# Head attention's maxima by tiles of one bank in place of two

### Which function is being tuned?

```python
scores = jnp.einsum('bhqd,bhkd->bhqk', Q, K_blk) * SCALE
M_ij = scores.max(axis=-1, keepdims=True)
m_new = jnp.maximum(m, M_ij)
corr = jnp.exp(m - m_new)
exp_scores = jnp.exp(scores - m_new)
chunk_sum = exp_scores.sum(axis=-1, keepdims=True)
l_new = chunk_sum * corr + chunk_sum
out_new = out * corr + jnp.einsum('bhqk,bhkd->bhqd', exp_scores, V_blk)
```

### What was edited?

`TILES` becomes 32 for a unit, each tile one bank: one head and 512 keys. Four banks go round in place of two pairs, in the same order of heads, halves and query tiles. Each matmul waits for its own bank and raises its own semaphore count, and VectorE reduces each bank by its own instruction. The work that VectorE does between the tiles keeps its place, in doubled counts (one place moves from after tile 8 of 32 to after tile 7, in the last unit).

```diff
-        TILES = G * QT
+        TILES = 2 * G * QT
-        max_ps = pairs[0:2]
+        max_ps = [half_of(pairs, i) for i in range(4)]
...
-                pair, q, half = s // (2 * QT), s // 2 % QT, s % 2
-                heads = slice(2 * pair, 2 * pair + 2)
+                pair, q, half, e = s // (4 * QT), s // 4 % QT, s // 2 % 2, s % 2
+                h = 2 * pair + e
                 dve.wait_ge(max_scored, unit * TILES + (s + 1))
                 if half == 0:
-                    dve.tensor_reduce(blk_max[:, u % 2, heads, q, 0], max_ps[half][:, :].rearrange("p (e k) -> p e k", e=2),
-                                      AX_X, ALU.max).then_inc(max_taken, 1)
+                    dve.tensor_reduce(blk_max[:, u % 2, h, q, 0:1], max_ps[s % 4], AX_X, ALU.max).then_inc(max_taken, 1)
                 else:
-                    dve.tensor_reduce(blk_max[:, u % 2, heads, q, 1:NBLK],
-                                      max_ps[half][:, :].rearrange("p (e n k) -> p e n k", e=2, k=KBLK),
+                    dve.tensor_reduce(blk_max[:, u % 2, h, q, 1:NBLK], max_ps[s % 4].rearrange("p (n k) -> p n k", k=KBLK),
                                       AX_X, ALU.max).then_inc(max_taken, 1)
...
-                wait(pe, max_taken, unit * TILES + (s - 1))
+                wait(pe, max_taken, unit * TILES + (s - 3))
                 q0 = part * CH + q * P
-                for e in range(2):
-                    rows = head_rows(2 * pair + e)
-                    mm = pe.matmul(max_ps[half][:, e * CH:(e + 1) * CH], q_st[g][rows, pair, q0:q0 + P],
-                                   k_st[g][rows, pair, half * CH:(half + 1) * CH], start=True, stop=True)
-                mm.then_inc(max_scored, 1)
+                rows = head_rows(2 * pair + e)
+                pe.matmul(max_ps[s % 4], q_st[g][rows, pair, q0:q0 + P], k_st[g][rows, pair, half * CH:(half + 1) * CH],
+                          start=True, stop=True).then_inc(max_scored, 1)
```

More of the change, by code:

```diff
@@ L365, in batch @@
                                 row_maxima(unit + ahead, u + ahead)
-                        if i == 1 and not (first and u == 0):
+                        if i == 3 and not (first and u == 0):
                             copy_acc(unit - 1)
-                        if u == 2 and i == 4 and not first:
+                        if u == 2 and i == 8 and not first:
                             den.invert(dve, b - 1)
-                        if last and u == UNITS - 1 and i == 1:
+                        if last and u == UNITS - 1 and i == 3:
                             mlp.divide(dve, 0, 0, 0)
-                        if last and u == UNITS - 1 and i == 3:
+                        if last and u == UNITS - 1 and i == 6:
                             mlp.front(dve, 0, 0)
@@ L399, in _ @@
             for j in range(4):
-                copy_piece(0, j, max_ps[j // 2][:, j % 2 * CH:(j % 2 + 1) * CH])
+                copy_piece(0, j, max_ps[j])
             for j in range(4, PIECES):
@@ L462, in project, with max_score @@
                 mm.then_inc(projected, 1)
-            def max_pair(n, unit, u, s):
+            def max_score(n, unit, u, s):
                 g, part = u % UNITS // 2, u % 2
-                pair, q, half = s // (2 * QT), s // 2 % QT, s % 2
+                pair, q, half, e = s // (4 * QT), s // 4 % QT, s // 2 % 2, s % 2
                 if s == 0 and part == 0:
                     pe.wait_ge(stack_loaded[g], n * 96 + 96)
-                wait(pe, max_taken, unit * TILES + (s - 1))
+                wait(pe, max_taken, unit * TILES + (s - 3))
                 q0 = part * CH + q * P
-                for e in range(2):
-                    rows = head_rows(2 * pair + e)
-                    mm = pe.matmul(max_ps[half][:, e * CH:(e + 1) * CH], q_st[g][rows, pair, q0:q0 + P],
-                                   k_st[g][rows, pair, half * CH:(half + 1) * CH], start=True, stop=True)
-                mm.then_inc(max_scored, 1)
+                rows = head_rows(2 * pair + e)
+                pe.matmul(max_ps[s % 4], q_st[g][rows, pair, q0:q0 + P], k_st[g][rows, pair, half * CH:(half + 1) * CH],
+                          start=True, stop=True).then_inc(max_scored, 1)
             def score_tile(b, u, tile, h, last):
@@ L510, in _ @@
             for j in range(4):
-                project(0, j, max_ps[j // 2][:, j % 2 * CH:(j % 2 + 1) * CH])
+                project(0, j, max_ps[j])
             for j in range(4, PIECES):
@@ L516, in _ @@
             for s in range(TILES):
-                max_pair(0, 0, 0, s)
-            for s in range(2):
-                max_pair(0, 1, 1, s)
+                max_score(0, 0, 0, s)
+            for s in range(4):
+                max_score(0, 1, 1, s)
             pe.wait_ge(const_set, 5)
             turn_max(0)
-            for s in range(2, LEAD):
-                max_pair(0, 1, 1, s)
+            for s in range(4, LEAD):
+                max_score(0, 1, 1, s)
             def batch(b, first, last):
@@ L530, in ahead_max @@
                         def ahead_max(h):
[L531 to L534, removed]
+                            for e in range(2):
+                                i = 4 * tile + 2 * h + e
+                                ahead, s = 1 + (i + LEAD) // TILES, (i + LEAD) % TILES
+                                if not (last and u + ahead >= UNITS):
+                                    max_score(b + (u + ahead) // UNITS, unit + ahead, u + ahead, s)
                         def values_before(half):
```

### What does the profiler show before the change?

One profiled execution on the slowest core, in us unless ns is written; L12 is line 12 of the kernel. 1 busy time (PEld: TensorE's weight loads), 2 busy tenths in 40 slices (PEclk: granted clock), 3 DMA queues, 4 the chain that ended last, 5 costly groups with the idle time before them and its releaser, 6 DMA issues. The chain is left out here.

```text
span 2639.8 us, 43638 instructions
## 1 busy us (share of the span) xinstructions
PE 2481.5 (94%) x17032; PEld 1235.5 (47%) x17032; DVE 1806.9 (68%) x3016; ACT 1581.1 (60%) x2930; POOL 296.8 (11%) x449
## 2 busy tenths in 40 slices
PE   5999999999999999999999999999999989866876
PEld 2344444444444444444444354554554557654655
DVE  5789888888888888888899323322322257766776
ACT  1788888888888888888888632222222234434553
POOL 0100101101001001011000101101101000013441
PEclk6899999999999999999999999999999999988998
DMA  6221211302212113022111100000000000000001
GB/s 172 70 73 38 89 36 32 103 22 49 87 47 89 39 32 103 22 49 87 38 24 30 31 25 24 13 24 24 16 21 0 0 1 1 1 1 0 17 17 33
DMA packets 54285, 104.31 MB, mean 40 GB/s; under 512 B 8208, under 2 KB 29872, under 8 KB 51888
## 3 DMA queue, kind: packets, MB, share of 16 engines
q1 hardware_dynamic: 54080, 101.52, 13.5%
HBM read 56.90 MB, written 43.55 MB: 38 GB/s over the span
## 5 line engine op out<-in xcount | busy, mean ns | idle before, releaser
L413 ACT ACTIVATE prob<-pair 128x512 f32<-128x512 f32 x2048 | 1110.6, 595 | 236.4 <-PE pair L484 198.4
L323 DVE TENSOR_REDUCE blk_max<-pair 128x2 f32<-128x1024 f32 x512 | 626.0, 1223 | 171.9 <-PE pair L474 155.2
L497 PE MATMUL pair<-prob,v_pad 128*32 128x256 f32 x8192 | 657.6, 393 | 6.8 <-ACT prob L413 0.6
L326 DVE TENSOR_REDUCE blk_max<-pair 128x16 f32<-128x1024 f32 x512 | 621.2, 1213 | 0.0
L474 PE MATMUL pair<-k_stack,q_stack 34*128 34x512 f32 x2048 | 520.1, 465 | 24.0 <-DMA q_stack<-z_scr 12.7
L484 PE MATMUL pair<-q_stack,k_stack 34*128 34x512 f32 x2048 | 531.6, 455 | 0.2
L484 PEld LDWEIGHTS pair<-q_stack,k_stack 34*128 34x128 f32 x2048 | 240.1, 185 | 263.2 <-ACT prob L413 214.6
L474 PEld LDWEIGHTS pair<-k_stack,q_stack 34*128 34x128 f32 x2048 | 209.3, 187 | 258.4 <-issue 170.2
L497 PEld LDWEIGHTS pair<-prob,v_pad 128*32 128x32 f32 x8192 | 161.5, 108 | 305.1 <-issue 146.1
L854 DVE SCALAR_TENSOR_TENSOR gated<-pair,w_s,silu 128x512 f32<-128x512 f32 x64 | 48.1, 751 | 353.6 <-ACT silu L905 261.4
L897 ACT ACTIVATE hid<-pair,w_g 128x512 f32<-128x512 f32 x128 | 88.0, 687 | 306.2 <-PE pair L953 306.0
(11 more groups left out here) (173 smaller groups left out, 2115.4 us busy)
## 6 DMA issues: line engine op xcount, KB each, us to landing
q_stack<-q_scr SPq DMA_DIRECT2D x64, 256.0 KB
k_stack<-k_scr SPq DMA_DIRECT2D x64, 256.0 KB
q_scr<-X SPq DMA_DIRECT2D x7, 2048.0 KB, 6.9
k_scr<-X SPq DMA_DIRECT2D x14, 1024.0 KB, 10.7
X<-in_xT SPq DMA_DIRECT2D x8, 512.0 KB, 5.3
o_scr<-oT SPq DMA_DIRECT2D x256, 16.0 KB
inv<-r_scr SPq DMA_DIRECT2D x16, 256.0 KB, 3.3
o_in<-o_scr SPq DMA_DIRECT2D x16, 256.0 KB, 3.7
```

The source lines that it names most:

```text
L323: dve.tensor_reduce(blk_max[:, u % 2, heads, q, 0], max_ps[half][:, :].rearrange("p (e k) -> p e k", e=2), AX_X, ALU.max).then_inc(max_tak ...
L326: dve.tensor_reduce(blk_max[:, u % 2, heads, q, 1:NBLK], max_ps[half][:, :].rearrange("p (e n k) -> p e n k", e=2, k=KBLK), AX_X, ALU.max) ...
L413: act.activation(prob[:, tile % 2, h, :], ring[bank_of(("s", tile * G + h))][:, :], ACT.Exp, scale=SCALE0).then_inc(exp_done, 1)
L497: mm = pe.matmul(acc[32 * h:32 * h + 32, cols], v_pad[g % 2][:, tile, h, :], prob[:, tile % 2, h, cols], start=(tile == 0 and half == 0), ...
```

### How long did it take before?

| what | us |
|---|---|
| median of 3 runs | 2651.21 |
| profiled execution, its own time | 2641.61 |
| its span | 2639.8 |
| TensorE busy in the span | 2481.5 (94%) |
| VectorE busy in the span | 1806.9 (68%) |
| ScalarE busy in the span | 1581.1 (60%) |
| of the 300 us from 600 to 900: TensorE, VectorE, ScalarE busy | 297.76, 264.69, 245.97 |

### What was expected?

TensorE was taken to set the pace in the head attention, VectorE close behind. Added reduce time and shorter waits nearly cancel, leaving a 10 us loss: 2651 + 10 = 2661 us, range 2615 to 2710.

### What happened to the run time?

The edit cost 0.70% of the run time.

The changed kernel takes 2665.52 us (median of 8 runs) against 2646.14 us (8 runs) before. The ratio is 1.0070, with a 95% interval of 1.0052 to 1.0087: slower by some 18.5 us, if the ratio is taken. Executions in which a chip held a lower clock for long are left out of every ratio here.

A forecast was written before the change was run, and what follows sets the result against it.

The forecast's parts named there:

- the 10 us: Head attention: the loss left after gain and growth of waits nearly cancel, added to 2651 us.
- a growth of waits: Head attention: some waits grow as VectorE catches up more slowly after its copy and row maxima; no total given.
- The price of a reduce: VectorE, each key tile: one-bank reduce 0.60 us, four 2.40, 0.14 more than before; 1.1 us a unit, 72 over 64.
- The idle time as a cushion: VectorE ahead of its reduces: 2.4 us of idle a unit set against 1.1 us of added work.
- The gain that was set against it: TensorE's weight-load waits for VectorE: earlier start and earlier free banks remove part of 0.75 us a unit, at most 48 us.
- How the loss arises: After VectorE's copy and row maxima: it catches up by 0.08 us a key tile in place of 0.22.
- The rival: TensorE's hand-over in halves: a second wait and count for each pair cost time; posed with the experiments, no chance given.

### Why was the prediction right, and where steps of it missed?

The main cause of the outcome: VectorE's four reduces of one bank take 0.12 us more for a key tile (one of a unit's eight blocks of 128 keys) than its two of two banks, and twice in a plain unit (one of the 64 without a projection or a reciprocal) TensorE waits for the end of just that chain. With VectorE's reduces put back to pairs, and TensorE waiting and counting for each matmul as changed, a plain unit went from 22.06 to 21.87 us, against 21.83 before. With the reduces over the first 512 keys cut to 448, and every wait, count and matmul as in the changed kernel, the kernel went back to 0.9987 of the time before (interval 0.9965 to 1.0009), and a plain unit to 21.79 us.

The time forecast, 2661 us within 2615 to 2710, held: 2665.5 us, a loss of some 18.5 us where 10 were forecast. That the sum came so near is partly luck: the 10 us were what was left between a gain that did not come and a growth of waits that was not worked out.

**The price of a reduce** was put at 0.60 us for one bank, from the distance between the copy's start and the next instruction's, so 2.40 us for a key tile in place of 2.26. Measured: four take 2.40 us from the first reduce to the copy behind them, two took 2.28. The size was right to 0.02 us. The next instruction starts 0.598 us behind a reduce of 512 elements and 1.141 us behind one of 1024 (medians), so one instruction more for the same elements costs 2 x 0.598 - 1.141 = 0.055 us. The Trainium skill (Vector Engine (DVE) Microarchitecture Reference, 5.2 Measured stream behaviour on trn2) puts the fixed part of an instruction in a row of others at about 75 ns; the trace agrees in kind, and a further instruction cost 55 ns here.

**The idle time as a cushion**: 2.4 us of idle a unit were to take up the 1.1 us of added work. Most of it was taken up so: a plain unit grew by 0.23 us, not 1.1, and six of its eight steps did not move at all. This is why the change costs 0.7% and not the 72 us of the full sum (2.7%).

**The gain that was set against it is the step that failed most.** The prediction had part of 0.75 us of waits a unit go, at most 48 us in all, because VectorE may start on the first head of a pair and a bank comes free earlier, and it took gain and loss "nearly to cancel". No such gain came. The pair's two matmuls run side by side and end together (in the trace they start 3 to 4 ns apart and take 0.50 us each): VectorE's first reduce started 0.53 us behind their start, 0.54 before (697.06 to 697.59 and 683.74 to 684.28; the medians of some 170 such starts are the same), so 0.01 us was won. And TensorE writes the two heads one right after the other; the first bank's early release is no use, since the second head's load waits for the fourth reduce, which ends later than the pair's reduce did. In the seventh key tile the values behind a pair start 0.46 us after it in place of 0.34. The 48 us themselves were misread: they came from 30.3 us in which weight loads stood idle for VectorE, from 300 to 1200 us, and such idle time need not stop TensorE, whose matmuls were busy for 893.9 of these 900 us. With the reduces over the first 512 keys cut to 448 these waits came to 87.0 us, in a kernel that lost nothing.

**How the loss arises** missed too: it was put down to a slower catching up behind VectorE's copy of the values' bank and its row maxima. Behind the copy VectorE catches up in the second and third steps of a plain unit, behind the row maxima in the fifth. The third and the fifth did not grow (2.90 and 3.49 us before and after), and the second grew by what the copy itself came late, as the shorter reduces below show. What the runs showed in place of a slow catching up: at two places a unit, VectorE starts from idle, does one key tile's reduces, and TensorE needs their end at once: for the copy of the values' bank, and for the second head's bank in the seventh key tile. Each place costs 0.12 to 0.13 us. With the two reduces of a unit right ahead of the copy cut to 448 keys, and those behind it left as changed, the first place's step went back from 2.78 to 2.63 us while the second's stayed at 2.60, and a plain unit came to 21.93 us, halfway. Other units lose more: those with two or three key tiles followed by projections 0.34 to 0.35 us, the one with a projection and the reciprocal 0.47. In that unit a second place moved, beside the one that is named with the change: the reciprocal comes after the ninth of the unit's 32 tiles, between the two heads of a pair, in place of after the tenth. No run has it back in its place; with the reduces cut to 448 keys and the reciprocal where the change has it, this unit took 23.13 us against 23.17 before.

**The rival**, that a wait and a count for each matmul cost TensorE, fell: with these kept and VectorE reducing pairs again, each pair counted by one, the ratio was 1.0009 (0.9989 to 1.0029). With TensorE handing over pairs and VectorE reducing banks it was 1.0063 (1.0040 to 1.0087).

**What stays open**: in the two profiles the first copy comes at 91.0 and 96.8 us, and no run ties those 5.8 us to the change. They go with the clock. From 75 to 90 us the granted clock was 0.85 of 2.4 GHz before, a mean over both of its levels, and 0.50, that is 1.2 GHz throughout, after; TensorE was busy all the while (stretch, its length, busy us and instructions of PE, PEld, DVE, ACT, POOL, then clock, DMA share, GB/s). Before:

```profile
75.00:90.00 15.00, 15.00 (x118) 5.95 (x114) 10.69 (x10) 11.02 (x21) 0.00 (x0) 0.85 0.01 3
90.00:105.00 15.00, 14.90 (x136) 6.18 (x134) 13.16 (x14) 12.33 (x24) 4.83 (x5) 1.00 0.04 8
```

After:

```profile
75.00:90.00 15.00, 15.00 (x78) 5.78 (x78) 7.46 (x12) 7.71 (x14) 0.00 (x0) 0.50 0.01 3
90.00:105.00 15.00, 14.89 (x124) 5.97 (x122) 12.82 (x21) 11.40 (x21) 0.00 (x0) 0.95 0.03 7
```

In these 30 us TensorE did 52 matmuls fewer after (202 against 254). At the 136 in 15 us of the full clock that is 5.7 us of work, an estimate, so the later rise of the clock would account for the 5.8 us. Why it rose later stays open.

The kernel that differed from the changed one only by two shorter reduces a unit, ahead of the copy:

```profile
75.00:90.00 15.00, 15.00 (x134) 6.35 (x132) 13.81 (x24) 12.37 (x23) 0.00 (x0) 1.00 0.04 8
```

It had the full clock there and its first copy at 85.5 us. So the start varied by 11 us between two nearly equal kernels, in one execution of each; the 17.3 us of the regular units are the part of the loss that is shown.

### What carries over to other kernels?

A smaller tile for a finer hand-over pays only if the receiver can start earlier by it or the sender can use the freed half; where the sender fills both halves together and needs both back, it buys only the fixed part of more instructions. To price the loss, look not at busy shares or at sums of waits but for the places in a round where the other engine's chain begins from idle and its end is waited for: here the added 0.12 us came through in full at two such places, and at the other six steps not at all. A kernel in which the disputed instructions are merely made shorter, with all waits kept, shows in one run whether their length sets the time; that nothing else of the change costs takes a second kernel, with these instructions alone put back.

### What did the hardware show that was not expected?

A wait that stands as an instruction of its own makes a waiting engine start later. With VectorE reducing pairs and each reduce raising its count by two, the page held 44662 instructions, 1024 more than with a count by one (43638), a reduce that began from idle started 0.637 us behind its matmuls in place of 0.568 (medians of over 200 each), and a plain unit took 22.01 us in place of 21.87, a ratio of 1.0041 against 1.0009. Nothing else differed but the numbers that are waited for. An experiment can bring in such a cost by itself, so the number of its instructions is to be compared with that of the kernel first.

Two matmuls side by side that each raise a count hand over some 0.025 us later than two that raise one: 0.568 us against 0.543 before the change, from the matmuls' start to the reduce that needs both. With the reduces raising by two it was 0.637 against 0.611. The Trainium skill (TensorE: Matmul & The Clock Gate, The cost: per-tile semaphore tail) says that such increments serialize, at 26.3 ns for each; the traces here agree in size.
